# Attention over sixteen heads: the last group of four heads as two groups of two

## The diff under test

The list `GROUPS` gives for each group the sequence, the first head and the number of heads. All are of four heads, but the last one of the second sequence becomes two groups of two. The formulas that assumed four heads a group are replaced by lists that are computed from `GROUPS`: `STEPS` (group, keys), `SCORES` (step, head), `MAXIMA` (one for two heads and 128 queries), `FIRST` and `BEGIN` (number of the first maximum and score of a group), and `SPREAD`, which says behind which score of a group each of the maxima for later work is issued. For groups of four the resulting order of the instructions is that of before. `again`, `copied_again`, `context`, `values` and `into_queries` work on the heads of the group alone.

```diff
-    GROUPS = [(s, g) for s in range(2) for g in range(4)]
-    EACH = 2 * TQ
-    LAST = len(GROUPS) * TQ - 1
+    GROUPS = [(s, h, 4) for s in range(2) for h in range(0, AH, 4)]
+    GROUPS[-1:] = [(1, AH - 4, 2), (1, AH - 2, 2)]
+    STEPS = [(i, keys) for i in range(len(GROUPS)) for keys in range(TQ)]
+    SCORES = [(M, e) for M, (i, _) in enumerate(STEPS) for e in range(GROUPS[i][2])]
+    MAXIMA = [(i, q, h) for i, (s, at, n) in enumerate(GROUPS) for q in range(TQ) for h in range(at, at + n, 2)]
+    FIRST = [sum(n for _, _, n in GROUPS[:i]) * TQ // 2 for i in range(len(GROUPS) + 1)]
+    BEGIN = [sum(n for _, _, n in GROUPS[:i]) * TQ for i in range(len(GROUPS) + 1)]
+    SPREAD = {(4, 4): (-1, 1, 2, 5, 6, 9, 10, 12), (4, 2): (1, 5, 9, 12), (2, 2): (-1, 1, 3, 4), (2, 4): (-1, 0, 1, 2, 3, 4, 5, 6)}
...
             def again(i):
-                s, g = GROUPS[i]
+                s, h, n = GROUPS[i]
                 pe.wait_ge(neg_ok, i + 1)
                 emptied(pe, "again", i)
                 for q in range(TQ):
-                    for b in range(2):
-                        at = 8 * q + 2 * g + b
-                        m = pe.transpose(as_blocks(score_bank("again", i))[:, 2 * q + b, :], blocks(s, 0)[:, at * 128:(at + 1) * 128], t.identb[:, :])
+                    for b in range(n // 2):
+                        at = 8 * q + h // 2 + b
+                        m = pe.transpose(as_blocks(score_bank("again", i))[:, n // 2 * q + b, :], blocks(s, 0)[:, at * 128:(at + 1) * 128], t.identb[:, :])
...
             def values(M):
-                i, keys = divmod(M, TQ)
-                s, g = GROUPS[i]
-                pe.wait_ge(exp_ok, 4 * (M + 1))
+                i, keys = STEPS[M]
+                s, h, n = GROUPS[i]
+                pe.wait_ge(exp_ok, BEGIN[i] + n * (keys + 1))
                 if not keys:
                     if M:
-                        pe.wait_ge(cx_ok, M // TQ)
+                        pe.wait_ge(cx_ok, i)
...
-                for j in range(4):
-                    last = pe.matmul(cx[32 * j:32 * j + 32, :], t.va[:, s, keys, 4 * g + j, :], pt[:, M % PR, j, :],
+                for j in range(n):
+                    p = 32 * ((h + j) % 4)
+                    last = pe.matmul(cx[p:p + 32, :], t.va[:, s, keys, h + j, :], pt[:, M % PR, j, :],
                                      start=keys == 0, stop=keys == TQ - 1)
...
-            for M in range(LAST + 1):
-                i, m = divmod(M, TQ)
-                u = EACH * (i + 1) + 2 + 2 * m
-                if not m:
+            for i, (s, h, n) in enumerate(GROUPS):
+                due = SPREAD[n, GROUPS[i + 1][2]] if i + 1 < len(GROUPS) else ()
+                u = FIRST[i + 1] + 2
+                if -1 in due:
                     maxima(u)
-                score(4 * M + 3)
-                if m < TQ - 1:
-                    score(4 * M + 4)
-                    maxima(u + 1)
-                    score(4 * M + 5)
-                    maxima(u + 2)
-                    score(4 * M + 6)
-                    values(M)
-                else:
-                    maxima(u + 1)
-                    if i + 1 < len(GROUPS):
-                        again(i + 1)
-                    values(M)
-                    for e in range(RING):
-                        score(4 * M + 4 + e)
+                for k in range(n * TQ):
+                    if BEGIN[i] + k + RING < BEGIN[i + 1]:
+                        score(BEGIN[i] + k + RING)
+                    if k in due:
+                        maxima(u + due.index(k))
+                    if k % n == n - 1 and k < n * TQ - 1:
+                        values(TQ * i + k // n)
+                if i + 1 < len(GROUPS):
+                    again(i + 1)
+                values(TQ * i + TQ - 1)
+                for e in range(RING):
+                    score(BEGIN[i + 1] + e)
...
             def copied_again(i):
-                s, g = GROUPS[i]
+                s, h, n = GROUPS[i]
                 a.wait_ge(again_ps, i + 1)
-                a.activation(t.qT[:, s, 2 * g:2 * g + 2, :].rearrange("p b (q t) -> p q b t", q=TQ),
-                             as_blocks(score_bank("again", i)).rearrange("p (q b) t -> p q b t", q=TQ), ACT.Copy).then_inc(again_ok, 1)
-
-            def context(G):
-                s, g = divmod(G, 4)
-                a.wait_ge(cx_ps, TQ * (G + 1))
-                a.activation(t.cx[:, g, :, s, :], cx[:, :].rearrange("p (c t) -> p c t", c=TILES), ACT.Copy).then_inc(cx_ok, 1)
+                a.activation(t.qT[:, s, h // 2:(h + n) // 2, :].rearrange("p b (q t) -> p q b t", q=TQ),
+                             as_blocks(score_bank("again", i))[:, 0:TQ * n // 2, :].rearrange("p (q b) t -> p q b t", q=TQ),
+                             ACT.Copy).then_inc(again_ok, 1)
+
+            def context(i):
+                s, h, n = GROUPS[i]
+                o = slice(32 * (h % 4), 32 * (h % 4 + n))
+                a.wait_ge(cx_ps, TQ * (i + 1))
+                a.activation(t.cx[o, h // 4, :, s, :], cx[o, :].rearrange("p (c t) -> p c t", c=TILES), ACT.Copy).then_inc(cx_ok, 1)
```

More of the change, by code:

```diff
@@ L1386, in attention @@
     rows2 = [slice(0, 64), slice(64, 128)]
-    GROUPS = [(s, g) for s in range(2) for g in range(4)]
-    EACH = 2 * TQ
-    LAST = len(GROUPS) * TQ - 1
+    GROUPS = [(s, h, 4) for s in range(2) for h in range(0, AH, 4)]
[6 more added lines that the diff above has]
+    SPREAD = {(4, 4): (-1, 1, 2, 5, 6, 9, 10, 12), (4, 2): (1, 5, 9, 12), (2, 2): (-1, 1, 3, 4), (2, 4): (-1, 0, 1, 2, 3, 4, 5, 6)}
     ring = []
-    for M in range(LAST + 1):
-        ring += [("again", M // TQ)] * (M % TQ == 0) + [("score", 4 * M + e) for e in range(4)]
+    for n, (M, e) in enumerate(SCORES):
+        ring += [("again", STEPS[M][0])] * (e == 0 and STEPS[M][1] == 0) + [("score", n)]
     place = {job: k for k, job in enumerate(ring)}
@@ L1468, in maxima @@
             def maxima(u):
-                if u >= len(GROUPS) * EACH:
+                if u >= len(MAXIMA):
                     return
-                s, g = GROUPS[u // EACH]
-                q, h2 = u % EACH // 2, 2 * g + u % 2
+                i, q, h = MAXIMA[u]
+                s = GROUPS[i][0]
                 if u >= 2:
@@ L1477, in maxima @@
                     pe.wait_ge(va_ok, 1)
-                if u == len(GROUPS) // 2 * EACH:
+                if u == FIRST[[s for s, _, _ in GROUPS].index(1)]:
                     pe.wait_ge(tr_ok, 3 * TQ)
                 for r in range(2):
-                    m = pe.matmul(mb[u % 2][:, r, :], t.qT[rows2[r], s, h2, q * 128:(q + 1) * 128], t.kT[rows2[r], s, h2, :],
+                    m = pe.matmul(mb[u % 2][:, r, :], t.qT[rows2[r], s, h // 2, q * 128:(q + 1) * 128], t.kT[rows2[r], s, h // 2, :],
                                   start=True, stop=True)
@@ L1489, in again @@
                 for q in range(TQ):
-                    for b in range(2):
-                        at = 8 * q + 2 * g + b
-                        m = pe.transpose(as_blocks(score_bank("again", i))[:, 2 * q + b, :], blocks(s, 0)[:, at * 128:(at + 1) * 128], t.identb[:, :])
+                    for b in range(n // 2):
+                        at = 8 * q + h // 2 + b
+                        m = pe.transpose(as_blocks(score_bank("again", i))[:, n // 2 * q + b, :], blocks(s, 0)[:, at * 128:(at + 1) * 128], t.identb[:, :])
                 m.then_inc(again_ps, 1)
             def score(n):
-                M, e = divmod(n, 4)
-                if M > LAST:
+                if n >= len(SCORES):
                     return
-                i, keys = divmod(M, TQ)
-                s, g = GROUPS[i]
-                h2, r = 2 * g + e // 2, e % 2
+                M, e = SCORES[n]
+                i, keys = STEPS[M]
+                s, h = GROUPS[i][0], GROUPS[i][1] + e
                 if not keys and not e:
@@ L1504, in score @@
                 emptied(pe, "score", n)
-                pe.matmul(score_bank("score", n)[:, :], t.kT[rows2[r], s, h2, keys * 128:(keys + 1) * 128], t.qT[rows2[r], s, h2, :],
-                          start=True, stop=True).then_inc(sc_ps, 1)
+                pe.matmul(score_bank("score", n)[:, :], t.kT[rows2[h % 2], s, h // 2, keys * 128:(keys + 1) * 128],
+                          t.qT[rows2[h % 2], s, h // 2, :], start=True, stop=True).then_inc(sc_ps, 1)
             def values(M):
-                i, keys = divmod(M, TQ)
-                s, g = GROUPS[i]
-                pe.wait_ge(exp_ok, 4 * (M + 1))
+                i, keys = STEPS[M]
+                s, h, n = GROUPS[i]
+                pe.wait_ge(exp_ok, BEGIN[i] + n * (keys + 1))
                 if not keys:
                     if M:
-                        pe.wait_ge(cx_ok, M // TQ)
+                        pe.wait_ge(cx_ok, i)
                     else:
@@ L1532, in _ @@
             pe.wait_ge(k0_ok, TQ)
-            for u in range(EACH):
+            for u in range(FIRST[1]):
                 maxima(u)
-                turned(2 * TQ + u)
```

(37 more changed lines are left out.)

## What the kernel has to compute

```python
N_HEADS, D_HEAD = 16, 8
B, S, d = X.shape                                   # 8, 512, 128
h = rmsnorm(X, norm1_w)
q = (h @ wq).reshape(B, S, N_HEADS, D_HEAD)         # k, v likewise
scores = jnp.einsum('bshd,bthd->bhst', q, k) * scale
attn = jax.nn.softmax(scores, axis=-1)
ctx = jnp.einsum('bhst,bthd->bshd', attn, v).reshape(B, S, d)
X = X + ctx @ wo
# then: rmsnorm, router, shared expert and top-2 of 8 experts, added to X
```

## Where the time went without the edit

| what | value |
|---|---|
| median of 3 runs | 3049.96 us (3049.11 to 3058.96) |
| the profiled execution, its own time | 3054.62 us |
| span of its profile | 3053.0 us |
| PE (TensorE matmul) busy | 2377.0 us, 78% |
| DVE (VectorE) busy | 1836.9 us, 60% |
| ACT (ScalarE) busy | 1439.9 us, 47% |
| POOL (GpSimd) busy | 1047.2 us, 34% |
| mean granted TensorE clock | 0.864 of full speed |

### Its profile

How to read it: one execution, slowest core, us unless ns; L and a number is a source line. 1 busy time by engine, 2 the same in 40 slices (tenths; PEclk the granted TensorE clock), 3 DMA queues, 4 the chain that set the end, 5 groups by cost and what they waited for, 6 DMA issues and landing times. The chain is left out here.

```text
span 3053.0 us, 75788 instructions
## 1 busy us (share of the span) xinstructions
PE 2377.0 (78%) x31979; PEld 1557.6 (51%) x32011; DVE 1836.9 (60%) x3872; ACT 1439.9 (47%) x2495; POOL 1047.2 (34%) x1381
## 2 busy tenths in 40 slices
PE   3788886879678888687957888768795788876888
PEld 1466665336346656523635666652363556665245
DVE  3666555766457564585555666458555557636845
ACT  3455542762444553285245455338424545533742
POOL 2554553200145554410034555440003556444000
PEclk7799887899779888899977898779997779887999
DMA  2000000010000000001000000000100000000010
GB/s 58 2 2 2 2 2 1 1 54 1 9 2 2 2 2 3 1 1 54 1 8 2 2 2 2 3 1 1 54 1 9 2 2 2 3 2 1 1 54 8
DMA packets 35724, 27.83 MB, mean 9 GB/s; under 512 B 5022, under 2 KB 34726, under 8 KB 35366
## 3 DMA queue, kind: packets, MB, share of 16 engines
q1 hardware_dynamic: 35366, 22.75, 2.7%
HBM read 20.65 MB, written 2.10 MB: 7 GB/s over the span
## 5 line engine op out<-in xcount | busy, mean ns | idle before, releaser
L1054 DVE SCALAR_TENSOR_TENSOR conv_acc<-conv_ps,taps,conv_acc 128x506 f32<-128x506 f32 (+2 forms) x576 | 427.9, 744 | 129.9 <-ACT conv_acc L846 118.9
L1624 DVE TENSOR_REDUCE row_max<-max_ps 128x2 f32<-128x1024 f32 x256 | 303.8, 1221 | 41.5 <-PE max_ps L1481 39.6
L1608 ACT ACTIVATE probs<-sT_ps 128x512 f32<-128x512 f32 x512 | 268.4, 614 | 53.1 <-PE sT_ps L1505 53.0
L561 PE MATMUL conv_ps<-hT,w_kqv 128*128 128x512 f32 x384 | 252.6, 745 | 9.4 <-DVE conv_acc L1054 5.2
L1863 ACT ACTIVATE gate_silu<-gate_ps 128x512 f32<-128x512 f32 x144 | 85.5, 597 | 265.4 <-PE up_ps L1802 264.1
L846 ACT ACTIVATE conv_acc<-conv_ps,taps 128x512 f32<-128x512 f32 x192 | 131.5, 685 | 156.6 <-PE conv_ps L561 155.9
L577 PE MATMUL work_ps<-ident,conv_out 128*128 128x128 f32 x768 | 141.9, 315 | 70.6 <-ACT conv_out L863 48.9
L1183 DVE TENSOR_TENSOR o_sq<-work_ps,mod_rows 128x128 f32<-128x128 f32 x64 | 18.6, 290 | 288.9 <-PE work_ps L790 288.9
L1505 PE MATMUL sT_ps<-q_T,k_T 64*128 64x512 bf16 x512 | 159.1, 401 | 41.5 <-ACT probs L1608 29.1
L1341 POOL TENSOR_TENSOR o_var<-o_var,minus_half 128x6 f32<-128x6 f32 x64 | 125.6, 1962 | 184.6 <-DVE o_var L1174 184.6
L1266 POOL TENSOR_TENSOR seg_rhs<-g,tri 128x512 f32<-128x512 f32 x48 | 50.3, 1048 | 396.5 <-DVE g L1025 241.7
(11 more groups left out here) (347 smaller groups left out, 5634.3 us busy)
## 6 DMA issues: line engine op xcount, KB each, us to landing
gate_up_w<-in_L_ffn_e_gate SPq DMA_DIRECT2D x4, 1024.0 KB, 5.5
gate_up_w<-in_L_ffn_e_up SPq DMA_DIRECT2D x4, 1024.0 KB, 7.9
down_w<-in_L_ffn_e_down SPq DMA_DIRECT2D x8, 512.0 KB, 8.7
x<-in_L_attn_hidden_states SPq DMA_DIRECT2D x10, 256.0 KB, 3.9
out<-h_ffn SPq DMA_DIRECT2D x16, 128.0 KB, 2.5
w_kqv<-in_L_attn_Wv SPq DMA_DIRECT2D x1, 768.0 KB
wg<-in_L_attn_Wg SPq DMA_DIRECT2D x1, 768.0 KB
wo<-in_L_attn_Wo SPq DMA_DIRECT2D x1, 768.0 KB
```

What stands on the lines that cost most here:

```text
L561: pe.matmul(conv(b), t.w[:, w * 128:(w + 1) * 128], t.hT[:, :, PAD + start:PAD + start + N], start=True, stop=True).then_inc(conv_ps, 1)
L1054: ve.scalar_tensor_tensor(out=ac[:, b % 2, :, d:N], in0=conv(b)[:, :, 0:N - d], scalar=t.taps[:, w, j:j + 1], in1=ac[:, b % 2, :, d:N], op ...
L1608: a.activation(pt[:, M % PR, e, :], score_bank("score", n)[:, :], ACT.Exp).then_inc(exp_ok, 1)
L1624: v.tensor_reduce(mx[:, s, q, h:h + 2], mb[u % 2][:, :, :], AX, ALU.max).then_inc(max_ok, 1)
```

## On the chip

The kernel needs nearly the same time, 0.50% more.

With the change the kernel takes 3068.57 us (median of 10 runs, 3057.75 to 3072.07) against 3049.53 us before (10 runs, 3040.85 to 3058.96). The ratio is 1.0050, 95% interval 1.0032 to 1.0067: about 15 us slower, where 5.5 us were forecast. The time is outside the predicted range and the interval lies above 0.3%.

The account below looks back on a forecast made before the run. The last group was taken as bound by a loop between TensorE and ScalarE. 2.0 us added less 0.58 removed gives 1.4 us a round, 5.6 us in four rounds: 3055.5 us, range 3046 to 3061.

Parts of the forecast that it names:

- the account of the value steps: Last group: a value step of two heads costs nearly as much as one of four, about 0.9 us, serving only two exponentials.
- The relief at the end of the seventh group: Before the next group's scores: no wait of 0.52 us for VectorE, copy about 0.6 instead of 1.02 us; 0.58 us less.
- the term for the seventh group: From the seventh group to the next group's scores: these start at about 2911.14 instead of 2911.72, 0.58 us less a round.
- The second term: Two groups of two heads replace the last group of four: 6.8 and 7.2 us, 14.0 against 12.0, 2.0 us more a round.
- The rival: Value steps of two heads halve to about 0.5 us, two groups take about 11 us, each round gains 1.6 us: about 3043.5 us.

## Afterwards

### Why the prediction came out too low

The prediction said 5.5 us slower, 3046 to 3061 us, with 0.12 for slower by over 0.3%. The kernel is 15 us slower (1.0050, 1.0032 to 1.0067). The direction was right, and so was the account of the value steps; a second cost, the clock, was not in it.

**Main cause.** The split adds 3.45 us to each of four rounds, between the start of the query copy of the seventh group (the one ahead of the two small ones) and the end of the last context copy (24.91 us before, 28.36 us after), 13.8 us in all. 2.72 us of it are the two groups of two, which take 14.71 us where the one group of four took 11.99; 1.30 us are a fall of TensorE's granted clock to its 1.2 GHz level for about 3.3 us in the group ahead of them; 0.58 us come off because the step to the next group no longer waits for VectorE and copies half as many columns. With the split undone, and with it the order of maxima that goes with it, and all the rest of the change kept, the time is that of before (1.0002, 0.9987 to 1.0018) and the stretch is 24.91 us again.

**The relief at the end of the seventh group: right, but overrun.** The prediction let the next scores start 0.58 us earlier. In the rounds where the clock stayed up (maxima of that group moved back to the front) they started 12.34 us after the copy against 12.92 us before, exactly that 0.58 us. In the change they start at 13.64 us.

**The step that failed: the term for the seventh group was a gain of 0.58 us and nothing else.** The prediction saw that the group would have fewer maxima, counted this only as a gain, and put at nothing what it does to TensorE's clock there; the rest of the group was taken to keep its pace. But the first maxima pairs of the group were also what TensorE did while it waited for exponentials. With four maxima instead of eight, and the first only behind the group's fifth score, TensorE has 16 matmul records in the 4 us ahead where it had 20, the clock falls to 0.50, the next value step takes 1.93 us in place of 1.06, and ScalarE waits 1.62 us behind it where it waited 0.32. That costs 1.30 us a round, 5.2 us in all, more than half of the miss of 9.7 us. That the order of the matmuls is enough, without a small group: with all groups of four and only these maxima issued later, the clock fell at the same place in all four rounds, with the same value step of 1.93 us. (That kernel took 3098.63 us in one run, as VectorE's late maxima and two more falls came on top.) Issuing the four maxima earlier, the first at the group's front, kept the clock up in three rounds of four of the profiled execution and brought the time to 1.0028 (1.0013 to 1.0043).

The Trainium skill, on the page "TensorE: Matmul & The Clock Gate", section "Part 1: The HAM clock gate", says that "the default state is throttled, and activity releases the throttle". The rows agree in that the clock fell behind stretches with less TensorE work. They also show that it takes no long pause: the longest wait in the 4 us ahead of the fall is 0.53 us. The moment goes with it too. With one pair of matmuls added at the front, whose result nobody reads, two stretches with the same 3.15 us of TensorE work ended once with a fall and once without, and which it was went with a shift of less than 0.2 us in when the clock had last risen. So less TensorE work at the front of the group makes the fall possible; what decides in a borderline round was seen only as this coincidence, and its cause stays open.

**The second term: right mechanism, too small.** The prediction said that a value step of two heads costs nearly as much as one of four, since the heads write different partitions and overlap, and put the two groups at 14.0 us. A step of two heads took 1.05 us against 1.06 us for four, and held TensorE 0.98 us, not 0.92; steps followed each other at 1.30 us, not 1.23. Over the six such distances that is 0.4 us. In addition the first exponential of the last group came 0.76 us after its first scores instead of 0.48 (0.48 in the group ahead). That 0.28 us is in all four rounds, and with halved value matmuls too; its cause stays open. Measured 14.71 us: 0.7 us a round, 2.8 us in all, is the rest of the miss that can be assigned. With value matmuls of half the length the two groups take 12.47 us, so TensorE's value steps are most of what they wait for. No group of four was run with halved value matmuls, so how the 2.72 us split between the doubled steps and the fixed ends of a further group is not shown. The Trainium skill, on the page "TensorEngine Tiling (Array Packing)", section "Tiling Modes", says that tiles of 128 rows by 32 columns work independently, four at a time; the 1.06 us for four heads and 1.05 us for two agree with it.

**The rival: fell.** The way to the other side was that two heads would halve a value step. They do not (1.05 us). And the 11 us that the two groups were then to take was too low as well: with half the queries left out of the value matmuls a step held TensorE 0.56 us, and the small groups still took 12.47 us, more than the 11.99 us of the group of four.

**What the sum left over.** 5.6 us predicted, 5.2 us of clock and 2.8 us of small groups give 13.6 us, against the 13.8 us measured between that copy and the end of the attention. The ratio says 15.2 us, with an interval of 9.8 to 20.4. The rest of a round varies from execution to execution by up to some us with the same instructions: 725.9 to 729.7 us before, 720.5 to 726.2 us with the maxima moved.

### What to carry to other kernels

Splitting the last unit of a software pipeline shortens the part in which one engine has nothing left to do only if a split unit costs the other engines half. Here the value matmuls run four heads side by side in the array, so a half-filled step costs a full one; count steps of the engine, not heads. And before matmuls are moved or thinned in a stretch where TensorE often waits, look at its granted clock in windows of a few us: work that is off the critical path may be what keeps the critical matmuls at full speed, and what is saved may be paid back at 1.2 GHz. Here 1.30 of the 3.45 us a round came from the order chosen for the maxima, and the other order that was tried won back only part of it.

### What the runs showed of the hardware

- TensorE's clock fell to its 1.2 GHz level with no wait of TensorE longer than 0.53 us in the 4 us ahead, and 2.86 us of 3.99 busy.
- Rounds that look the same can differ: with 3.15 us of TensorE work in the same 4.10 us and the same order, one round fell and another did not. In the three runs with two matmuls at the front of the group, no fall went with a last rise 64.2 us or more ahead of the copy (six rounds), a fall with 64.0 to 64.1 us (six rounds); the fall cost 1.30 us each time. What the runs show is that these go together, not why.
- Later maxima alone brought three falls a round. The second came in a wait of TensorE of 2.69 us, and the third held from the last group's first value step on (12.4 us at 0.50), though TensorE was busy 11.13 of these 12.40 us.
- Making TensorE's work shorter can lower its clock: with halved value matmuls and the clock up in the seventh group, it fell in the last group in both such rounds (25.74 and 26.25 us from the query copy to the end of the attention, where the sum of the two gains gives 24.8).
- A value step whose heads write different 32 partitions of one bank took 1.06 us for four heads and 1.05 us for two; with 256 columns in place of 512, two heads took 0.62 us.
